# Values of two head pairs projected in one job in the causal attention stage

## What was changed

In the causal stage one set of four value jobs makes the values of two pairs. Each job covers two blocks of 128 tokens and 256 columns of the weights, where one covered four blocks and 128 columns. Two of the four jobs are placed in each pair, and the tile `vp` becomes twice as wide, with 256 columns for each block and two buffers as before. The opening makes all four jobs of the first two pairs. At a turn the transposes come first and the value jobs last, since the values of both new pairs need the new x. The biased stage keeps jobs of one pair.

```diff
@@ -65,6 +65,7 @@
         self.at1 = 4 if causal else NB
         self.mx = [(i, c) for i in range(NB) for c in range(2) if not causal or 4 * c <= i]
         self.NMX = len(self.mx)
+        self.VP = 2 if causal else 1
         self.mt_unit = 14
         self.mx_blocks = [2] * (self.U // 2)
         self.lead = sum(self.mx_blocks[self.U // 2 - (1 if causal else 2):])
@@ -104,7 +105,12 @@
         if self.causal and g % 3 == 1 and g // 3 < HF:
             out[10].append(("cut", g // 3))
         item = lambda u, k: out[u].append(("item", g + 2, k)) if g + 2 < GP else None
-        value = lambda u, k: out[u].append(("v", g + 1, k)) if g + 1 < GP else None
+        nv = self.VP
+
+        def value(u, k):
+            if g // nv + 1 < GP // nv:
+                out[u].append(("v", g // nv + 1, 2 * (g % nv) + k))
+
         if g + 1 < GP:
             out[10 if self.causal else 12].append(("mt", g + 1))
             if self.biased:
@@ -125,7 +131,7 @@
         if self.causal:
             plan = {"item": (0, 2, 4, 6), "rs": (3, 7), "v": (5, 8)}
             if turn:
-                plan = {"v": (1, 2), "rs": (3, 7), "xt": (4, 5), "item": (6, 7, 8, 9)}
+                plan = {"xt": (1, 2), "rs": (3, 7), "item": (4, 5, 6, 8), "v": (9, 11)}
             elif after:
                 plan = {"item": (0, 2, 4, 6), "rs": (3, 7), "v": (1, 5), "y": (9, 10), "t": (11,)}
         if g > 0:
@@ -184,6 +190,7 @@
             return used[-1]
 
         U, NMX, NZ = st.U, st.NMX, 9
+        VP, NV = st.VP, 2 * st.VP
         ah = sb("ah", [P, 3, T], F32R)
         al = sb("al", [P, 3, T], F32R)
         bh = sb("bh", [P, 3, T], F32R)
@@ -192,7 +199,7 @@
         prob = sb("prob", [P, PR, 2, CH])
         psum_p = sb("psum_p", [P, 2, 2, CH])
         z = sb("z", [P, NZ, T])
-        vp = sb("vp", [P, 2, NB, P])
+        vp = sb("vp", [P, 2, NB, VP * P])
         recip = sb("recip", [P, 2, CH])
         x2 = sb("x2", [P, 2, NB, D])
         yT = sb("yT", [P, T])
@@ -267,7 +274,7 @@
 
             kind, of, k = (job + (0,))[:3]
             if of == 0 and kind in ("xt", "v"):
-                return (misc, pv)[k][:, :]
+                return (misc, pv)[k % 2][:, :]
             if of == 0 and kind == "item":
                 return sT[:, k // 2, k % 2, :]
             if of == B - 1 and kind in ("y", "t"):
@@ -312,7 +319,7 @@
                 elif kind == "item":
                     pe.wait_ge(lo_done, 4 * of + k + 1)
                 elif kind == "v":
-                    pe.wait_ge(v_done, 2 * of + k + 1)
+                    pe.wait_ge(v_done, NV * of + k + 1)
                 elif kind == "rs":
                     pe.wait_ge(rs_read, of + 1)
                 elif kind == "xt":
@@ -359,9 +366,11 @@
                     mm(out, wab[:, side + 1, cols], xh[:, half(c)], start=False, stop=True)\
                         .then_inc(ab_full, 1)
                 elif kind == "v":
-                    cols = slice((of % NPAIR) * P, (of % NPAIR + 1) * P)
-                    for n in range(4):
-                        o, rows = out[:, n * P:(n + 1) * P], slice((4 * k + n) * P, (4 * k + n + 1) * P)
+                    at, wide = VP * of % NPAIR * P, VP * P
+                    cols = slice(at, at + wide)
+                    for n in range(NB // NV):
+                        i = NB // NV * k + n
+                        o, rows = out[:, n * wide:(n + 1) * wide], slice(i * P, (i + 1) * P)
                         mm(o, xh[:, rows], wv[:, 0, cols], start=True, stop=False)
                         mm(o, xl[:, rows], wv[:, 0, cols], start=False, stop=False)
                         last = mm(o, xh[:, rows], wv[:, 1, cols], start=False, stop=True)
@@ -439,14 +448,15 @@
                     if s > 0:
                         pe.wait_ge(pv_read, s)
                     if c == 0:
-                        pe.wait_ge(v_done, 2 * g + 2)
+                        pe.wait_ge(v_done, NV * (g // VP + 1))
                 if st.causal and j >= 4 * c:
                     pe.wait_ge(diag_done, NB * g + j + 1)
                 else:
                     pe.wait_ge(exp_done, k + 1)
                 lo, end = st.lo(c, j), u + 1 == U or u + 1 == st.at1
                 for hd in range(2):
-                    last = mm(pv[heads(hd), lo:CH], vp[:, g % 2, j, heads(hd)], prob[:, k % PR, hd, lo:CH],
+                    at = g % VP * P + hd * DH
+                    last = mm(pv[heads(hd), lo:CH], vp[:, g // VP % 2, j, at:at + DH], prob[:, k % PR, hd, lo:CH],
                               start=j == 0, stop=end)
                 last.then_inc(pv_done, 1)
 
@@ -458,9 +468,11 @@
             for n in range(NMX):
                 maxima(0, n)
                 if n == 2:
-                    for k in range(2):
+                    for k in range(NV):
+                        if k >= 2:
+                            pe.wait_ge(v_done, k - 1)
                         misc_job(("v", 0, k))
-                    pe.wait_ge(v_done, 2)
+                    pe.wait_ge(v_done, NV)
                 if n in (4, 6, 8, 10):
                     misc_job(("item", 1, n // 2 - 2))
             misc_job(("mt", 0))
@@ -516,10 +528,10 @@
                     dst = ah if k < 2 else bh
                     copy(dst[:, of % 3, half(k % 2)], src).then_inc(hi_done, 1)
                 elif kind == "v":
-                    act.wait_ge(v_full, 2 * of + k + 1)
+                    act.wait_ge(v_full, NV * of + k + 1)
                     if of >= 2:
-                        act.wait_ge(pv_done, (of - 1) * U)
-                    copy(vp[:, of % 2, 4 * k:4 * k + 4, :].rearrange("p i n -> p (i n)"), src)\
+                        act.wait_ge(pv_done, VP * (of - 1) * U)
+                    copy(vp[:, of % 2, NB // NV * k:NB // NV * (k + 1), :].rearrange("p i n -> p (i n)"), src)\
                         .then_inc(v_done, 1)
                 elif kind == "xt":
                     act.wait_ge(xT_full, 2 * of + k + 1)
```

## The program it belongs to

```python
q = jnp.einsum('ahe,bce->bach', W_Q, x)      # 16 heads of 64
k = jnp.einsum('ahe,bce->bach', W_K, x)
v = jnp.einsum('ahe,bce->bach', W_V, x)
scores = jnp.einsum('bach,baCh->bacC', k, q)
masked = jnp.where(causal, scores, jnp.float32(-MASK_VAL))
attn = jax.nn.softmax(masked / np.float32(np.sqrt(D_HEAD)), axis=-1)
z = jnp.einsum('bacC,baCh->bach', attn, v)
out = jnp.einsum('aeh,bach->bce', W_O, z)
x = _layernorm(x + out)
```

## Baseline

| what | value |
|---|---|
| time, median of 3 | 4347.36 us |
| profiled execution, its own time | 4350.9 us |
| span of the profiled execution | 4349.2 us |
| PE busy (TensorE matmul) | 3864.7 us, 89% |
| PEld busy (TensorE weight load) | 2205.7 us, 51% |
| DVE busy (VectorE) | 3243.0 us, 75% |
| POOL busy (GpSimd) | 2938.9 us, 68% |
| ACT busy (ScalarE) | 1925.3 us, 44% |

### Its profile

One profiled execution on the slowest core, in us unless ns is written; L12 is line 12 of the kernel. 1 busy time (PEld: TensorE's weight loads), 2 busy tenths in 40 slices (PEclk: granted clock), 3 DMA queues, 4 the chain that ended last, 5 costly groups with the idle time before them and its releaser, 6 DMA issues. The chain is left out here.

```text
span 4349.2 us, 63343 instructions
## 1 busy us (share of the span) xinstructions
PE 3864.7 (89%) x22554; PEld 2205.7 (51%) x22554; DVE 3243.0 (75%) x5670; ACT 1925.3 (44%) x3478; POOL 2938.9 (68%) x2166
## 2 busy tenths in 40 slices
PE   7999999999788889899899848999999999999964
PEld 4555555555455555555555424555455444545533
DVE  6876878868487777877876648887888788878826
ACT  3443444434355455455455313444444444434423
POOL 3776767667536777877787835777677677767740
PEclk8999999999889999999999968999999999999987
DMA  3000100000010000100100021221222121212121
GB/s 55 21 22 1 38 14 25 10 6 1 27 59 20 28 19 28 38 19 28 33 28 10 6 59 30 41 34 30 39 32 43 30 40 30 43 22 44 19 59 30
DMA packets 98073, 125.90 MB, mean 29 GB/s; under 512 B 28928, under 2 KB 76480, under 8 KB 97760
## 3 DMA queue, kind: packets, MB, share of 16 engines
q1 hardware_dynamic: 97760, 121.86, 13.2%
HBM read 103.69 MB, written 18.12 MB: 28 GB/s over the span
## 5 line engine op out<-in xcount | busy, mean ns | idle before, releaser
L845 POOL TENSOR_TENSOR s_psum_p<-s_psum_p,s_prob 128x1024 f32<-128x1024 f32 (+3 forms) x640 | 1336.9, 2089 | 387.0 <-ACT s_prob L550 336.7
L550 ACT ACTIVATE s_prob<-s_sT 128x1024 f32<-128x1024 f32 (+2 forms) x896 | 792.0, 931 | 842.9 <-DVE s_sT L701 474.1
L449 PE MATMUL s_pv<-s_prob,s_vp 128*64 128x512 f32 (+3 forms) x3584 | 798.9, 567 | 3.9 <-POOL s_prob L830 3.9
L657 DVE CUSTOM_DVE_ANT_0 s_mx<-s_mx,s_strip 128x512 f32<-128x512 f32 x628 | 422.0, 714 | 161.8 <-PE s_mx L406 159.1
L1734 POOL TENSOR_TENSOR s_psum_p<-s_psum_p,s_prob 128x1024 f32<-128x1024 f32 x192 | 462.1, 2407 | 108.0 <-ACT s_prob L1457 106.2
L1457 ACT ACTIVATE s_prob<-s_sT 128x1024 f32<-128x1024 f32 x256 | 262.7, 1026 | 581.5 <-PE s_sT L1321 581.4
L706 DVE RECIPROCAL s_recip<-s_recip 128x128 f32<-128x128 f32 x512 | 452.7, 922 | 34.8 <-ACT s_recip L497 34.8
L406 PE MATMUL s_mx<-s_bh,s_ah 64*128 64x512 f32 (+2 forms) x1756 | 396.7, 447 | 87.2 <-DVE s_bm L647 39.0
L845 POOL TENSOR_TENSOR s_psum_p<-s_prob 128x1024 f32<-128x1024 f32 (+1 forms) x128 | 288.1, 2251 | 204.7 <-ACT s_prob L550 202.0
L449 PEld LDWEIGHTS s_pv<-s_prob,s_vp 128*64 128x64 f32 x3584 | 219.3, 137 | 369.0 <-issue 289.2
L647 DVE TENSOR_REDUCE s_bm<-s_mx 128x6 f32<-128x768 f32 (+2 forms) x376 | 360.0, 957 | 53.3 <-PE s_mx L406 44.6
(11 more groups left out here) (291 smaller groups left out, 7418.7 us busy)
## 6 DMA issues: line engine op xcount, KB each, us to landing
s_strip<-bias_rows SPq DMA_DIRECT2D x256, 144.0 KB, 5.8
s_wr<-gated_weights SPq DMA_DIRECT2D x32, 960.0 KB, 4.9
s_near<-bias_rows SPq DMA_DIRECT2D x256, 48.0 KB, 2.0
x<-s_x SPq DMA_DIRECT2D x10, 512.0 KB, 3.2
s_x<-x SPq DMA_DIRECT2D x8, 512.0 KB, 4.7
gated_weights<-s_side_hi SPq DMA_DIRECT2D x8, 480.0 KB, 2.6
gated_weights<-s_side_lo SPq DMA_DIRECT2D x8, 480.0 KB, 2.9
s_x<-in_L_attn_x_dram SPq DMA_DIRECT2D x4, 512.0 KB, 5.4
```

What stands on the lines that cost most here:

```text
L449: last = mm(pv[heads(hd), lo:CH], vp[:, g % 2, j, heads(hd)], prob[:, k % PR, hd, lo:CH], start=j == 0, stop=end)
L550: nc.scalar.activation(prob[:, k % PR, :, lo:CH], sT[:, k % 2, :, lo:CH], ACT.Exp, scale=st.scale).then_inc(exp_done, 1)
L657: last = nc.vector.tensor_tensor_reduce(out=mx[:, hd, :], in0=mx[:, hd, :], in1=strip[:, g % 2, hd, first:first + CH], scale=1.0, scalar=N ...
L845: nc.gpsimd.tensor_tensor(out[:, :, lo:CH], src, p[:, :, lo:CH], ALU.add)\
```

## Measured

Run time stayed within half a per cent, down by 0.45%.

The changed kernel takes 4330.93 us (median, 4327.79 to 4336.60) against 4347.84 us before (4346.91 to 4362.53): 16.9 us less, ratio 0.9955, 95% interval 0.9942 to 0.9969. It is faster, but by about half of the forecast 31.4 us, and 3 us outside the range. The profiled execution took 4329.32 us, its span is 4327.6 us.

What follows compares the result with a forecast made beforehand. The prediction took TensorE's order of work to set the causal stage's pace. Its terms summed as 4347.4 - 40 (shorter value jobs) + 8 (lost to waits) + 1 (opening) = 4316 us, range 4304 to 4328 us.

Steps and rivals of the forecast that it cites:

- TensorE paces the causal stage: Causal stage: TensorE's order of work sets the pace, busy 1020.33 of 1100 us; its idle is mostly short VectorE waits.
- halving their number in 64 value jobs: Causal stage's value jobs: six matmuls of 256 columns replace twelve of 128, freeing 0.62 us a job, 40 us of TensorE's path.
- The two small terms: Causal stage's opening and turns between batches: the opening about 1 us later, the turns costing little.
- the opening 1 us: Opening: four jobs stand where two stood, with a 0.60 us copy wait between; TensorE resumes about 1 us later than 37.39 us.
- The turns between batches: Causal stage's turns: value jobs move behind the transposes, costing little as the count of jobs is unchanged.
- I take a fifth as lost, 8 us: Causal stage: shorter jobs bring the next maxima earlier, some wait for VectorE's reductions; a fifth of the gain lost, 8 us.
- nothing changes in the later stages: Stages after the causal stage: no change claimed, with no term for them in the sum.

## Afterwards

### Why the direction was right and the size was not

**What was right.** The forecast said that TensorE paces the causal stage, that matmuls of 128 columns with full weight blocks start nearly as far apart as those of 256 (0.11 and 0.12 us), and that halving their number in 64 value jobs frees 0.62 us a job, 40 us in all. This is the main cause of the shorter time: a job freed 0.59 us, and TensorE's busy time up to the stage's store fell by 40.1 us, from 1069.72 to 1029.63. The mechanism was right; that the sum came out to within 0.1 us was luck, since it fell by 43.3 us in the repeated pair of profiles (1070.55 to 1027.25), and 0.59 us for 64 jobs make 38. With the wide product put back into narrow matmuls, and all else as changed, an ordinary pair returned from 30.64 to 31.25 us, where it had been 31.27. The Trainium skill, in "TensorE: Matmul & The Clock Gate", section "LDWEIGHTS (loading the stationary operand)", states that the time of a weight load goes with the columns of the weights, and its formula makes 107 ns of 128 columns, as an estimate. By that rule a matmul of 128 columns would be paced by its weight load rather than by its own columns; the distance between starts agrees, with 0.11 us, while each of these loads is recorded as 0.19 us long and overlaps the next. No run here changed the weights alone, so that the load is the reason was not shown.

**The two small terms.** The forecast gave the opening 1 us, for two more jobs and a wait of 0.60 us for a copy between them. The maxima behind the value jobs came at 38.48 us instead of 37.39 us, 1.09 us later, but this is luck. The jobs had begun 0.63 us later, at 34.44 instead of 33.81 us. They and the wait behind them took 4.04 us where they had taken 3.58, so four wide jobs cost 0.46 us more than two narrow ones, with 24 matmuls in either case, and TensorE did not wait for a copy between them. The turns between batches, forecast to cost little, gained: the first one takes 32.74 us instead of 34.79, and 33.70 us with the value jobs made narrow again, so 1.1 us of it is from the new order.

**The step that failed: "I take a fifth as lost, 8 us".** This term, for the waits of the row maxima on VectorE, was too small. TensorE's idle time up to the store rose by 14.3 us, from 110.85 to 125.19 us, where the forecast had 8 for the waits and 1 for the opening. The cause of the loss: in each ordinary pair one of the two value jobs lies beside a chain of VectorE that was already full. It masks and reduces one bank, makes two reciprocals (1.75 us), then masks and reduces the bank that the next maxima wait for. Before the change this chain ended 0.06 us before TensorE came for the bank. The shorter job brought TensorE there 0.57 us earlier, and it waited 0.61 us. So two jobs freed 1.18 us, and the pair got only 0.63 us shorter. With the two reciprocals cut from 128 to 8 columns, which leaves out part of the normalization, an ordinary pair of the changed kernel fell from 30.64 to 30.07 us, TensorE's idle time up to the store was 110.68 us, as before the change, and the kernel took 4311.08 us against 4353.67 for the kernel before. The same cut in the kernel before gave 4354.07 us, no gain. The added wait was thus this chain, and VectorE did not hold this place before.

This step explains 5.7 us of the 14.5 us by which the measured gain (16.9 us) missed the forecast (31.4 us): the causal stage became 25.75 us shorter. Another 4.1 us went between there and the end of the two profiled executions, whose spans differ by 21.6 us, and 4.7 us is the difference between these two executions and the medians. Both are taken up below.

The fifth was a guess. The timelines of the kernel before show a chain of VectorE between the maxima, and its end against TensorE's arrival (1064.53 against 1064.59 us) gives the lost share of that job as nearly all, and makes that of the other job small, since VectorE idled 0.42 us there, waiting for TensorE:

```profile
1052.09 1.23 DVE L647 TENSOR_REDUCE s_bm<-s_mx 128x8 f32<-128x1024 f32 x1 [0.42 <-PE s_mx L406]
```

After the change no new wait of TensorE stands behind that other job.

**The step "nothing changes in the later stages".** It was right for the work and wrong as a claim about one execution's time. In the first two profiles the gated stage, the second layer, was 1393.12 us before and 1397.08 us after, and so only 21.6 us of the 25.75 us were left at the end. With both run again side by side it was 1400.16 us before and 1396.51 us after. Over seven profiles it goes nearly in step with the time that TensorE's clock was granted at its lower level in it, from 160.9 us for the shortest to 185.0 us for the longest; that the clock is the cause was not shown apart. In the changed kernel TensorE idled 16.08 us for the stage's first load, and the granted clock of the first 20 us of the stage was 0.50, its lower level. The Trainium skill ("TensorE: Matmul & The Clock Gate", section "What's actually happening") states that the clock is set by how busy the array has been recently; this stretch agrees. Another shows it less plainly: in the opening with narrow value jobs TensorE was busy for 9.31 us of the 10 us from 34 us on, and the granted clock was 0.59.

**What stays open.** The stage is 26 and 28 us shorter in the two pairs of profiles, but the medians differ by 16.9 us (4347.84 to 4330.93) in the first comparison and by 21.7 us (4353.30 to 4331.56) in the second. The changed kernel's median repeats within 0.7 us. The kernel before moved by 5.5 us, and in its four sets of executions the medians are 4347.84, 4353.67, 4353.30 and 4354.10 us, so the first set is the odd one, and 21.7 us is probably nearer to what the change gives than 16.9. The second comparison's interval (ratio 0.9938 to 0.9972, that is 12 to 27 us) holds the profiles' 26 us but not 28. Why the first set was lower, and whether the rest is only the clock of the later stages, was not settled. Nor was it why the short reciprocals brought the changed kernel's median down by 19.9 us (4330.93 to 4311.08, not run side by side, four executions) where its causal stage became 13.5 us shorter.

### What to carry to other kernels

When a job on the pacing engine is shortened, follow the other engine's chain that runs beside it from the same release to the next one, and compare the two ends; a place without a wait in the profile is not a place with room: here it had 0.06 us. Small matmuls with full weight blocks are worth joining: six of 256 columns took 0.90 us to the next work where twelve of 128 took 1.49 us.

### What the runs showed of the hardware that I had not expected

At the low clock the distance between starts of matmuls of 128 columns with full 128 by 128 weights was 0.21 to 0.22 us, twice the 0.11 us at full clock; it scaled with the clock. In the profile with the value jobs made narrow again, where the opening has 48 such matmuls instead of 24, they and the wait behind them took 9.37 us instead of 3.58, and about half of the difference is the low clock (30 of them at 0.21 us instead of 0.11). The first pair began at 67.4 us instead of 60.9. In a repeat of the kernel before the clock was also low right behind these matmuls (the maxima at 37.24 us took 0.80 us, not 0.50), so it is not shown that the narrow jobs made it fall.

The Trainium skill gives about 81 ns as the sustained distance at 128 columns ("TensorE: Matmul & The Clock Gate", section "Back-to-back issue gap"). Here it was 0.11 us at full clock, and the measurement decides.

The gated stage, with the same code and the same number of instructions (6304 matmuls), took from 1393.12 to 1400.16 us in seven profiles, and from 160.9 to 185.0 us of it stood at the low clock. A difference of a few microseconds in a stage that the change does not touch is no effect of the change until it repeats.
